# Attention layer with modulated norms: half of the scores in rounded matmuls, queries computed three units ahead

## The chip, the cores and the metric

One NeuronCore of a Trainium2 chip runs the whole layer in one launch. The metric is the device time in microseconds (us). Of the kernel before, three runs on the chip took 882.73, 883.12 and 883.13 us; their median, 883.12, is the time that the change is compared with. A further execution was profiled, and all rows below come from that one.

## The reference

The layer takes 16 sequences ("batches") of 256 tokens by 256 features, in float32, and a conditioning vector for each. Cut to what matters:

```python
x = hidden_states                                  # (16, 256, 256)
sa, ca, ga, sb, cb, gb = (silu(c) @ wmod) in six parts   # per batch; ga, gb kept away from 0
h = layernorm(x) * (1 + ca) + sa
x = x + ga * attention(h)
h = layernorm(x) * (1 + cb) + sb
x = x + gb * ffn(h)                                # router, top half of the tokens, 256 -> 1024 -> 256

def attention(h):                                  # 16 heads, rank 192 for queries, rank 64 for keys and values
    q = rmsnorm(h @ wq_a.T, qw) @ wq_b.T           # per head 128 plain + 64 rotary columns
    kv_c, k_pe = split(h @ wkv_a.T, [64, 64])
    k_nope, v = split(rmsnorm(kv_c, kw) @ wkv_b.T)
    qf, kf = concat(q_nope, rope(q_pe)), concat(k_nope, rope(k_pe))
    scores = where(causal, qf @ kf.T * SCALE, lowest)
    return (softmax(scores) @ v) @ wo.T
```

## The kernel before

**Stages.** A front (to about 86 us) normalises the tokens, projects them to the low-rank queries and keys of all 16 batches, and multiplies weights together so that a head's score is one product of depth 128: 64 latent rows and 64 rotary rows. Attention follows (to about 675 us), then the feed-forward part. Attention handles one batch after the other: batch 0 written out, batches 1 to 14 in a hardware loop (`Fori`), batch 15 written out.

**Units.** A batch has eight units p = 0 to 7, of two heads j = 0, 1 each; u = 8b + p counts them through. Since the mask is causal, the first query tile (128 queries) of a head meets 128 keys and the second one 256, so a head has 384 score columns, `SCORE`. In a unit TensorE does, in this order: `scores(p)` (L589: for each head a matmul of 128 columns and one of 256 in full float32, head j into bank 1+j), `turn_probs(p-2)` (L600: six transposes of finished probabilities into banks 3 and 4), `queries(p+2)` (L568 to L575: ten matmuls of 256 columns in the rounded float32 kind, `F32R`, into bank 0, the only bank for them), in units 1 and 5 `weigh` (L617: probabilities times latent values for four units), in units 2 and 6 a projection of twelve rounded matmuls, in units 3, 7 and 0, 4 one of six (L448 to L450). Where a product is to be more exact than one rounded factor allows, both factors are split into a high and a low part (`_hi`, `_lo`, high is rounded, low is what is left) and three rounded matmuls are added up: high x high, high x low, low x high (`three`, L448 to L450).

**The way of a unit's queries.** `queries` fills bank 0: latent rows for both heads in the first 256 columns, rotary rows in the others. DVE multiplies the rotary half by the cosine and copies it with its lanes swapped (`rotate`, L928, L929, raises `a_rot`); ACT waits for `a_rot` and copies the latent rows to `query` (`latent_rows`, L1305, L1306, raises `a_latq`). `a_latq` is what lets TensorE write bank 0 again. POOL multiplies by the sine and adds (`finish_rope`, L1544 to L1549, raises `a_query`), then `scores` of the unit can start. The buffer `query` has two places.

**The way of the scores.** DVE adds the mask and takes the row minimum (`masked`, L916 and L918, raises `a_masked`), ACT takes the exponentials with their sums (`exps`, L1316), DVE inverts the sums (`invert`, L944), POOL multiplies (`normalise`, L1559, raises `a_norm`), TensorE turns, and DVE and ACT copy a head each to `pt` (`keep_pt`, L937 and L1326). `split_o` (DVE, L948) and `round_o` (ACT) split the weighted latents, `split_q` (DVE, L900 and L904) and `round_q` the next batch's low-rank queries.

**What sets the order.** Each engine runs its own program, written out by hand: the function `attention` of each engine says in which order its steps stand in a unit. Engines wait for each other by counting semaphores (`wait_ge`). An engine does not pass a waiting instruction. DMAs are issued by SP's program. Nothing is planned by costs or by a scheduler.

## Time and profile before

| profiled execution | value |
|---|---|
| its own time / the span of its instructions | 883.48 us / 881.7 us |
| TensorE matmuls (PE) busy | 858.1 us, 97% |
| TensorE weight loads (PEld) | 782.6 us, 89% |
| POOL | 690.7 us, 78% |
| DVE | 630.6 us, 72% |
| ACT | 621.0 us, 70% |
| chain that ended last | PE 88%, POOL 4%, DVE 4% |
| of it by line | L589 18%, L617 10%, L448 to L450 10% each, L600 9% |

The share of busy time says how long an engine had an instruction in it; the chain is followed back from the last instruction, at each step to what released it. Engines are named PE, DVE, ACT, POOL and SP; a row of a timeline gives start, duration, engine, line, operation, and output <- inputs. An "x2" says how many instructions a row holds; "[0.98 <-PE bank L600]" is idle time just before it and what ended it.

### The profile page before, as it was taken

The numbers are of one execution on the slowest core, as the hardware profiler recorded it, in microseconds if no ns is written. First come the engines' busy times: TensorE is split into PE (matmuls) and PEld (weight loads), VectorE is DVE, ScalarE is ACT, GpSimd is POOL, SyncE is SP. The second block draws the span as 40 slices with busy tenths as digits, with TensorE's granted clock in tenths as the row PEclk, the third lists the DMA queues.
The fourth block names the chain that finished last, engine by engine and source line by source line (L and its number), as shares of the span: only waits on it lengthen the run. The fifth ranks groups of instructions, "written<-read, shape, count | busy, mean of one in ns | idle before, by whom it ended". The sixth has DMA issues, their size and how long they took to land.

```text
span 881.7 us, 23982 instructions
## 1 busy us (share of the span) xinstructions
PE 858.1 (97%) x6856; PEld 782.6 (89%) x6856; DVE 630.6 (72%) x2704; ACT 621.0 (70%) x2109; POOL 690.7 (78%) x890
## 2 busy tenths in 40 slices
PE   6999999999999999999999999999998999999997
PEld 4677789999899998999989999899987999999997
DVE  6887667676676766767667676676767787777875
ACT  3687778777777777777777777777766655566553
POOL 2888888888988889888898888988887276767663
PEclk9999999999999999999999999999999999999999
DMA  9801000000000000000000000000003012211111
GB/s 316 253 2 45 1 3 8 0 6 0 6 6 0 6 0 6 6 0 6 0 6 6 0 6 0 6 6 0 6 1 115 13 60 59 59 55 46 49 46 42
DMA packets 20159, 27.63 MB, mean 31 GB/s; under 512 B 2240, under 2 KB 16320, under 8 KB 19616
## 3 DMA queue, kind: packets, MB, share of 16 engines
q1 hardware_dynamic: 19040, 26.81, 9.6%
q10 hardware_dynamic: 1056, 0.41, 0.2%
q0 software_dynamic: 32, 0.03, 0.1%
q8 instruction: 14, 0.23, 0.1%
q14 instruction: 17, 0.14, 0.1%
HBM read 22.99 MB, written 4.26 MB: 31 GB/s over the span
## 4 chain that ended last, share of the span: by engine, by line
PE 88%; POOL 4%; DVE 4%; issue 1%; ACT 1%; ACTq 0%; POOLq 0%; DVEq 0%
PE bank L589 18%; PE bank L617 10%; PE bank L448 10%; PE bank L449 10%; PE bank L450 10%; PE bank L600 9%; PE bank L568 3%; PE bank L574 3%; PE bank L569 3%; PE bank L575 3%; PE bank L570 3%; PE bank L486 2%; POOL probs L1559 1%; PE bank L670 1%; POOL rms_r L1500 1%
## 5 line engine op out<-in xcount | busy, mean ns | idle before, releaser
L1559 POOL TENSOR_TENSOR probs<-probs,row_inv 128x256 f32<-128x256 f32 (+1 forms) x256 | 210.1, 842 | 30.2 <-DVE row_inv L944 22.3
L1316 ACT ACTIVATE probs<-scored,row_min 128x128 f32<-128x128 f32 (+1 forms) x512 | 226.1, 445 | 1.2
L1326 ACT ACTIVATE pt<-bank 128x384 f32<-128x384 f32 x128 | 63.1, 493 | 117.9 <-PE bank L600 117.9
L916 DVE CUSTOM_DVE_ANT_0 scored<-bank,mask_pad 128x128 f32<-128x128 f32 x256 | 73.4, 287 | 99.4 <-issue 88.8
L1547 POOL TENSOR_TENSOR query<-pe_rot,pe_cos 64x256 f32<-64x256 f32 x128 | 92.9, 726 | 31.9 <-ACT query L1306 26.6
L589 PE MATMUL bank<-key_t,query 128*128 (+2 forms) x512 | 108.6, 335 | 1.7 <-POOL query L1549 1.6
L918 DVE CUSTOM_DVE_ANT_0 scored<-bank,mask_pad 128x256 f32<-128x256 f32 x256 | 107.4, 420 | 0.0
L600 PE MATMUL bank<-ident,probs 128*128 128x128 f32 x768 | 105.7, 274 | 1.5 <-DVE pt L937 1.0
L600 PEld LDWEIGHTS bank<-ident,probs 128*128 128x128 f32 x768 | 90.2, 141 | 17.8 <-POOL probs L1559 5.9
L589 PE MATMUL bank<-key_sw,query 128*128 (+2 forms) x512 | 104.7, 327 | 0.0
L1549 POOL TENSOR_TENSOR query<-pe_rot,pe_cos 64x256 f32<-64x256 f32 x128 | 94.1, 735 | 10.1
L1544 POOL TENSOR_TENSOR pe_rot<-pe_rot,rope 128x256 f32<-128x256 f32 x128 | 94.1, 735 | 9.8 <-DVE pe_rot L929 7.2
L1316 ACT ACTIVATION_READ_ACCUMULATOR probs<-scored,row_min 128x1 f32 x512 | 96.8, 189 | 0.0
L617 PE MATMUL bank<-pt,lat_now 128*64 128x256 f32 (+1 forms) x1024 | 90.3, 329 | 0.0
L928 DVE TENSOR_TENSOR pe_cos<-bank,rope 128x256 f32<-128x256 f32 x128 | 54.4, 425 | 48.8 <-PE bank L575 34.5
L568 PE MATMUL bank<-q_hi,wq_hi 128*128 128x256 f32 x256 | 83.1, 324 | 1.7 <-ACT query L1306 1.7
L617 PEld LDWEIGHTS bank<-pt,lat_now 128*64 128x64 f32 x1024 | 64.1, 137 | 22.8
L589 PEld LDWEIGHTS bank<-key_sw,query 128*128 128x128 f32 x512 | 77.3, 191 | 6.6
L1048 DVE TENSOR_TENSOR act_lo<-act_full,act_hi 128x512 fp32r<-128x512 f32 x64 | 60.4, 946 | 22.0 <-ACT act_full L1440 21.6
L448 PE MATMUL bank<-wq_hl,act_hi 128*128 128x256 f32 x256 | 73.6, 288 | 2.6 <-DVE act_lo L1048 2.5
L589 PEld LDWEIGHTS bank<-key_t,query 128*128 128x128 f32 x512 | 67.5, 190 | 8.5 <-issue 5.3
L448 PE MATMUL bank<-wout_hi,o_hi 128*128 128x256 f32 x256 | 72.6, 284 | 1.6 <-DVE o_lo L948 1.6
(168 smaller groups left out, 2692.3 us busy)
## 6 DMA issues: line engine op xcount, KB each, us to landing
mod_h<-mod_rows SPq DMA_DIRECT2D x16, 256.0 KB, 3.5
out_x<-f_out SPq DMA_DIRECT2D x15, 256.0 KB, 2.2
x_sb<-in_L_attn_hidden_states SPq DMA_DIRECT2D x3, 1024.0 KB, 15.5
mod_g<-mod_rows SPq DMA_DIRECT2D x16, 128.0 KB, 2.9
gate_a<-mod_rows SPq DMA_DIRECT2D x16, 128.0 KB, 2.9
qn_t<-in_L_ffn_w SPq DMA_DIRECT2D x2, 1024.0 KB, 7.6
wqn_nat<-in_wqn_rows SPq DMA_DIRECT2D x1, 1536.0 KB, 14.5
wmod_late<-in_L_wmod SPq DMA_DIRECT2D x1, 1024.0 KB, 12.5
```

The source lines that it names most:

```text
L448: mm(out_ap, lh, rh, start=start, stop=False, **kw)
L449: mm(out_ap, ll, rh, start=False, stop=False, **kw)
L568: mm(dst[tile], wq_hi0[:, w[tile]], q_hi0[:, :], start=(tile == 0), stop=False, skip_group_check=True)
L589: last = mm(bank[1 + j][:, q0:q0 + n], query[:, p % 2, j * S + q0:j * S + q0 + P], key, start=(q0 == 0), stop=True, skip_group_check=True)
L600: last = nc.tensor.transpose(bank[3 + j][:, n * P:n * P + P], probs[:, p % 2, j, n * P:n * P + P], ident[:, :])
L617: last = mm(bank[5 + i // 2][64 * j:64 * j + 64, (i % 2) * S + S - n:(i % 2) * S + S], lat_now[:, k * KL:k * KL + KL], pt[:, i, j, c0:c0 + ...
L918: v.tensor_tensor_reduce(out=o[:, P:SCORE], in0=s[:, P:SCORE], in1=mask_pad[:, :], scale=-SCALE, scalar=3.0e38, op0=ALU.add, op1=ALU.min, ...
L1316: last = a(probs[:, p % 2, j, c], scored[:, p % 2, j, c], ACT.Exp, scale=-1.0, bias=row_min[:, p % 2, n:n + 1], accum_out=row_sum[:, p % 2 ...
L1544: g.tensor_tensor(pe_rot[:, p % 2, :], pe_rot[:, p % 2, :], rope[:, S:2 * S], ALU.mult).then_inc(pool_step, 1)
L1547: g.tensor_tensor(query[0:64, p % 2, S:2 * S], pe_rot[0:64, p % 2, :], pe_cos[0:64, p % 2, :], ALU.add).then_inc(pool_step, 1)
L1549: g.tensor_tensor(query[64:128, p % 2, 0:S], pe_rot[64:128, p % 2, :], pe_cos[64:128, p % 2, :], ALU.add).then_inc(a_query, 1)
L1559: last = g.tensor_tensor(part, part, inv[:, :, t:t + 1].broadcast_to([P, 2, n]), ALU.mult)
```

## The change

- **Scores.** Of each head the first query tile stays a full float32 matmul (`near_scores`, 128 columns). The second tile's 256 columns are computed by three rounded matmuls (`far_scores`) from `late_hi`, `late_lo` (the second tile of the queries, split) and `key_hi`, `key_lo` (the batch's keys, split). They stand behind `turn_probs`.
- **Lead.** `queries` is issued three units ahead, behind `far_scores` and, in units 1 and 5, behind `weigh`. `query` has four places (the fourth over `mod_g`, whose first two loads on SP now wait for the last scores), and POOL's `finish_rope` and ACT's `latent_rows` go two units ahead.
- **ACT.** New: `round_late` in every unit and `round_key` twice a batch. `latent_rows` stands first in units 0, 3, 4 and 7 and in batch 0, and behind `keep_pt` in units 1, 2, 5 and 6. `swap_key` and `round_q` move.
- **DVE.** New: `split_late` in every unit, ahead of `rotate`, and `split_key` twice a batch. `keep_pt` goes to the front, `masked` is called head by head.
- **POOL.** `normalise` ahead of `finish_rope`.
- **Front.** The second batch's transposes and projection come earlier, DVE's `modulation(0)` stands ahead of its `shift`, and the queries of units 0, 1 and 2 are computed one step of the front earlier than those of 0 and 1 were.

The diff, cut to its core (buffers, SP, TensorE, DVE):

```diff
+        pe_cos, pe_rot = pe_both[:, :, 0, :], pe_both[:, :, 1, :]
+        query_n = sb("query_n", [P, 3, 2 * S], F32, a_ctx)
+        query = [query_n[:, n, :] for n in range(3)] + [query_3[:, :]]
...
+            sp.wait_ge(a_score, 2 * NP * B)
+            for slot in range(2):
+                load_g(slot, slot)
...
-            def scores(b, p, first=False):
+            def near_scores(b, p, first=False):
 
                 u = NP * b + p
                 pe.wait_ge(a_query, u + 1)
+                pe.wait_ge(a_latq, u + 1)
...
-                        last = mm(bank[1 + j][:, q0:q0 + n], query[:, p % 2, j * S + q0:j * S + q0 + P], key,
-                                  start=(q0 == 0), stop=True, skip_group_check=True)
+                    key = (key_t[:, bass.ds(b * S, P)], key_sw[:, bass.ds((b % 2) * S, P)])[j]
+                    mm(bank[1 + j][:, 0:P], query[p % 4][:, j * S:j * S + P], key, start=True, stop=True, skip_group_check=True)
+
+            def far_scores(b, p):
+
+                u = NP * b + p
+                pe.wait_ge(a_late, u + 1)
+                if p == 0:
+                    pe.wait_ge(k_split, 2 * (b + 1))
+                for j in range(2):
+                    cols = bass.ds((b % 2) * 2 * S + j * S, S)
+                    last = three(bank[1 + j][:, P:SCORE], (late_hi[:, p % 2, j, :], late_lo[:, p % 2, j, :]),
+                                 (key_hi[:, cols], key_lo[:, cols]), False, True, skip_group_check=True)
                     last.then_inc(a_score, 1)
...
-                    scores(b, p, first and p == 0)
+                    near_scores(b, p, first and p == 0)
                     if first and p == 0:
                         turn_q(B - 1)
                         turn_k(B - 1)
                     if not first or p >= 2:
                         turn_probs(*before(b, p, 2))
-                    if p + 2 < NP:
-                        queries(b, p + 2)
-                    elif not last:
-                        queries(b + 1, p + 2 - NP)
+                    far_scores(b, p)
                     if p % 4 == 1 and (not first or p >= 5):
                         weigh(*group(b, p, 5))
+                    if p + 3 < NP:
+                        queries(b, p + 3)
+                    elif not last:
+                        queries(b + 1, p + 3 - NP)
...
+                if 1 <= b < B - 2:
                     turn_x(b + 2)
                 project_x(b + 1, 0)
                 project_x(b + 1, 1)
+                if b == 0:
+                    turn_x(b + 2)
                 if b < 2:
                     modulation(b)
...
+            def split_key(b, half):
+
+                dve.wait_ge(k_hi_done, 2 * b + half + 1)
+                src = (key_t[:, bass.ds(b * S, S)], key_sw[:, bass.ds((b % 2) * S, S)])[half]
+                cols = bass.ds((b % 2) * 2 * S + half * S, S)
+                v.tensor_tensor(key_lo[:, cols], src, key_hi[:, cols].bitcast(F32), ALU.subtract).then_inc(k_split, 1)
+
+            def split_late(b, p):
 
                 u = NP * b + p
-                if not isinstance(b, int) or u >= 2:
+                dve.wait_ge(a_late_hi, u + 1)
+                src = query[p % 4].rearrange("p (j n) -> p j n", j=2)[:, :, P:S]
+                v.tensor_tensor(late_lo[:, p % 2, :, :], src, late_hi[:, p % 2, :, :].bitcast(F32), ALU.subtract).then_inc(a_late, 1)
...
-                    masked(b, p)
+                    if p == 5 and not last:
+                        split_q(b + 1, 0)
+                    if not first or p >= 2:
+                        keep_pt(*before(b, p, 2))
                     if first and p == 0:
                         keep_k(B - 1)
-                    if not first or p >= 1:
-                        invert(*before(b, p, 1))
-                    if p == 5 and not first:
-                        gate(b - 1, 1)
+                    if p == 5 and not last:
+                        split_q(b + 1, 1)
+                    masked(b, p, 0)
                     if p % 4 in (2, 3) and (not first or p >= 6):
                         split_o(*group(b, p, 4 + p % 4), p % 4 - 2)
-                    if not first or p >= 2:
-                        keep_pt(*before(b, p, 2))
-                    if p + 2 < NP:
-                        rotate(b, p + 2)
+                    masked(b, p, 1)
+                    if p + 1 < NP:
+                        split_late(b, p + 1)
                     elif not last:
-                        rotate(b + 1, p + 2 - NP)
+                        split_late(b + 1, 0)
+                    if p % 4 == 1:
+                        invert(b, p)
+                    if p + 3 < NP:
+                        rotate(b, p + 3)
+                    elif not last:
+                        rotate(b + 1, p + 3 - NP)
                     if last and p == 0:
...
+                    if p in (3, 4) and not last:
+                        split_key(b + 1, p - 3)
+                    if p % 4 != 1:
+                        invert(b, p)
                     if last and p == NP - 1:
                         normed2(1)
                         low_w(0)
                         low_w(1)
-
-                    if p == 4 and not first:
```

and DVE's front, ACT and POOL:

```diff
             for b in range(B):
+                if b == 1:
...
+            def round_late(b, p):
+
+                u = NP * b + p
+                act.wait_ge(a_query, u + 1)
+                act.wait_ge(a_latq, u + 1)
+                if not isinstance(b, int) or u >= 2:
+                    act.wait_ge(a_score, 2 * (u - 1))
+                src = query[p % 4].rearrange("p (j n) -> p j n", j=2)[:, :, P:S]
+                a(late_hi[:, p % 2, :, :], src, ACT.Copy).then_inc(a_late_hi, 1)
+
             def latent_rows(b, p):
 
                 u = NP * b + p
                 act.wait_ge(a_rot, u + 1)
-                if not isinstance(b, int) or u >= 2:
-                    act.wait_ge(a_score, 2 * (u - 1))
+                if not isinstance(b, int) or u >= 4:
+                    act.wait_ge(a_score, 2 * (u - 3))
                 src = bank[0]
-                a(query[0:64, p % 2, 0:S], src[0:64, 0:S], ACT.Copy)
-                a(query[64:128, p % 2, S:2 * S], src[64:128, 0:S], ACT.Copy).then_inc(a_latq, 1)
+                a(query[p % 4][0:64, 0:S], src[0:64, 0:S], ACT.Copy)
+                a(query[p % 4][64:128, S:2 * S], src[64:128, 0:S], ACT.Copy).then_inc(a_latq, 1)
...
-                        latent_rows(b, p + 1)
-                    elif not last:
-                        latent_rows(b + 1, 0)
+                    if p % 4 in (0, 3) or first:
+                        if p + 2 < NP:
+                            latent_rows(b, p + 2)
+                        elif not last:
+                            latent_rows(b + 1, p + 2 - NP)
...
+                    if p + 1 < NP:
+                        round_late(b, p + 1)
+                    elif not last:
+                        round_late(b + 1, 0)
                     exps(b, p, 0)
-                    if p in (0, 4) and not last:
-                        swap_key(b + 1, p // 4)
-                    if p == 5 and not last:
+                    if p in (0, 1) and not last:
+                        swap_key(b + 1, p)
+                    if p == 4 and not last:
                         round_q(b + 1, 0)
+                    exps(b, p, 1)
+                    if p == 4 and not last:
                         round_q(b + 1, 1)
-                    exps(b, p, 1)
+                    if p == 1 and not last:
+                        for half in range(2):
+                            round_key(b + 1, half)
                     if last and p >= NP - 2:
                         act.wait_ge(a_qgen, NP * B)
                         act.wait_ge(ld_ffn[0], 16)
...
-                    if p + 1 < NP:
-                        finish_rope(b, p + 1)
-                    elif not last:
-                        finish_rope(b + 1, 0)
                     if not first or p >= 1:
                         normalise(b, p - 1) if p else normalise(b - 1, NP - 1)
+                    if p + 2 < NP:
+                        finish_rope(b, p + 2)
+                    elif not last:
```

Left out here: new buffers and semaphores, `round_key`, the rest of the front (`latent_rows(0, 0)`, `finish_rope(0, 0)` one step earlier, and these of unit 1 ahead of attention). `three(out, (a_hi, a_lo), (b_hi, b_lo), ...)` is as before.

TensorE at the start of unit 2 in the loop, before: scores, transposes, then the queries of unit 4, which wait for `a_latq` of unit 3.

```order
L586 ISA [waits a_query]
L589 MATMUL bank<-key_t,query 128x128 [waits a_masked]
L589 MATMUL bank<-key_t,query 128x256
L589 MATMUL bank<-key_sw,query 128x128 [waits a_masked]
L589 MATMUL bank<-key_sw,query 128x256
L600 MATMUL bank<-ident,probs 128x128 [waits a_pt_even,a_norm]
L600 MATMUL bank<-ident,probs 128x128 x2
L600 MATMUL bank<-ident,probs 128x128 [waits a_pt_odd]
L600 MATMUL bank<-ident,probs 128x128 x2
L564 REGISTER_ALU
L568 MATMUL bank<-q_hi,wq_hi 128x256 [waits a_latq]
```

The same place now, from the transposes on: behind them stand the far scores (L468 to L470), and behind these the queries of unit 5, which wait for `a_latq` of unit 4. Right ahead of the piece stand the near scores, and ahead of these the queries of unit 4.

```order
L632 MATMUL bank<-ident,probs 128x128 [waits a_pt_even,a_norm]
L632 MATMUL bank<-ident,probs 128x128 x2
L632 MATMUL bank<-ident,probs 128x128 [waits a_pt_odd]
L632 MATMUL bank<-ident,probs 128x128 x2
L468 MATMUL bank<-key_hi,late_hi 128x256 [waits a_late]
L469 MATMUL bank<-key_hi,late_lo 128x256
L470 MATMUL bank<-key_lo,late_hi 128x256
L468 MATMUL bank<-key_hi,late_hi 128x256
L469 MATMUL bank<-key_hi,late_lo 128x256
L470 MATMUL bank<-key_lo,late_hi 128x256
L584 REGISTER_ALU
L590 MATMUL bank<-q_hi,wq_hi 128x256 [waits a_latq]
```

Between two sets of queries there is now only one unit's scores and transposes; the weighting (L649 in the new numbering) has moved ahead of the first of the two sets.

ACT in unit 2, before: the latent rows first, then rounding the weighted latents, the copy of the batch's latents, and the copy of the turned probabilities.

```order
L1301 REGISTER_ALU
L1303 REGISTER_ALU [waits a_rot]
L1305 ACTIVATE query<-bank 64x256 [waits a_score]
L1306 ACTIVATE query<-bank 64x256
L1338 REGISTER_ALU
L1340 REGISTER_ALU [waits a_pv]
L1341 ACTIVATE o_hi<-bank 128x512 [waits a_out]
L1330 REGISTER_ALU
L1334 ISA [waits a_pv]
L1334 ACTIVATE lat_now<-lat 128x128
L1326 ACTIVATE pt<-bank 128x384 [waits a_pv,a_ptr]
```

ACT in unit 2 now: the latent rows (L1392, L1393) stand last of these, with the rounding of the late queries (L1383) behind them.

```order
L1428 ACTIVATE o_hi<-bank 128x512 [waits a_out]
L1417 REGISTER_ALU
L1421 ISA [waits a_pv]
L1421 ACTIVATE lat_now<-lat 128x128
L1413 ACTIVATE pt<-bank 128x384 [waits a_pv,a_ptr]
L1388 REGISTER_ALU
L1392 ACTIVATE query_n<-bank 64x256 [waits a_score,a_rot]
L1393 ACTIVATE query_n<-bank 64x256
L1381 REGISTER_ALU [waits a_latq,a_query]
L1383 ACTIVATE late_hi<-query 128x256 [waits a_score]
```

The latent rows moved from the head of the unit to the place behind the copy of `pt`, which waits for TensorE's transposes (`a_ptr`).

DVE in unit 3, before, from the second head's masked scores to the rotation.

```order
L787 MEMSET spare 128x1 [waits a_score]
L916 ISA scored,row_min<-bank,mask_pad 128x128
L916 ISA row_min 128x1
L918 ISA scored,row_min<-bank,mask_pad 128x256
L918 ISA row_min 128x1
L944 RECIPROCAL row_inv<-row_sum 128x4 [waits a_norm,a_exp]
L947 REGISTER_ALU
L948 TENSOR_TENSOR o_lo<-bank,o_hi 128x512 [waits a_ohi]
L937 COPY pt<-bank 128x384 [waits a_pv,a_ptr]
L924 REGISTER_ALU
L928 TENSOR_TENSOR pe_cos<-bank,rope 128x256 [waits a_query,a_qgen]
L929 STREAM_SHUFFLE pe_rot<-bank 128x256
```

DVE in unit 3 now, from the split of the weighted latents to the rotation (L978, L979).

```order
L998 TENSOR_TENSOR o_lo<-bank,o_hi 128x512 [waits a_ohi]
L963 REGISTER_ALU
L824 MEMSET spare 128x1 [waits a_score]
L966 ISA scored,row_min<-bank,mask_pad 128x128
L966 ISA row_min 128x1
L968 ISA scored,row_min<-bank,mask_pad 128x256
L968 ISA row_min 128x1
L956 TENSOR_TENSOR late_lo<-query_n,late_hi 128x256 [waits a_late_hi]
L974 REGISTER_ALU
L978 TENSOR_TENSOR pe_both<-bank,rope 128x256 [waits a_query,a_qgen]
L979 STREAM_SHUFFLE pe_both<-bank 128x256
```

The split of the weighted latents moved in between the two heads, and the low part (L956), which waits for ACT's rounding, stands right ahead of the rotation.

## Rows read from the trace of the kernel before

**Rows 1.** Table of stretches: stretch, us, five engines' busy (instructions), PEclk, DMA, GB/s.
```profile
160.00:600.00 440.00, 440.00 (x3635) 402.82 (x3634) 302.94 (x1537) 339.88 (x1197) 378.46 (x491) 1.00 0.01 4
```
**Rows 2.** Timeline of TensorE, one unit: start, us, engine, line, op, out<-in.
```profile
338.00 0.82 PE L589 MATMUL bank<-key_t,query 128*128 x4
338.65 0.82 PE L589 MATMUL bank<-key_sw,query 128*128 x4
339.31 0.82 PE L600 MATMUL bank<-ident,probs 128*128 128x128 f32 x6
339.88 0.36 PE L568 MATMUL bank<-q_hi,wq_hi 128*128 128x256 f32 x1
340.08 0.28 PE L569 MATMUL bank<-q_hi,wq_lo 128*128 128x256 f32 x1
...
341.15 0.28 PE L448 MATMUL bank<-wout_hi,o_hi 128*128 128x256 f32 x1
...
341.86 0.82 PE L589 MATMUL bank<-key_t,query 128*128 x4
```
**Rows 3.** Timeline of TensorE, four units: first row, and first of the fifth.
```profile
333.32 0.92 PE L589 MATMUL bank<-key_t,query 128*128 x4
...
351.78 0.92 PE L589 MATMUL bank<-key_t,query 128*128 x4
```
**Rows 4.** Timeline of TensorE from 338.5 on: passes of the scores still running.
```profile
338.22 0.60 PE L589 MATMUL bank<-key_t,query 128*128 x2
```
**Rows 5.** Timeline of ACT in the same unit.
```profile
337.79 0.38 ACT L1305 ACTIVATE query<-bank 64x256 f32<-64x256 f32 x1
338.18 0.38 ACT L1306 ACTIVATE query<-bank 64x256 f32<-64x256 f32 x1
...
340.16 0.49 ACT L1326 ACTIVATE pt<-bank 128x384 f32<-128x384 f32 x1 [0.98 <-PE bank L600]
340.55 0.39 ACT L1316 ACTIVATE probs<-scored,row_min 128x128 f32<-128x128 f32 x1
```
**Rows 6.** Timeline of DVE in the same unit.
```profile
338.86 0.29 DVE L916 CUSTOM_DVE_ANT_0 scored<-bank,mask_pad 128x128 f32<-128x128 f32 x1 [1.20 <-issue]
...
339.52 0.28 DVE L916 CUSTOM_DVE_ANT_0 scored<-bank,mask_pad 128x128 f32<-128x128 f32 x1
...
340.07 0.17 DVE L944 RECIPROCAL row_inv<-row_sum 128x4 f32<-128x4 f32 x1
340.16 0.66 DVE L948 TENSOR_TENSOR o_lo<-bank,o_hi 128x512 fp32r<-128x512 f32 x1
340.74 0.55 DVE L937 COPY pt<-bank 128x384 f32<-128x384 f32 x1
341.35 0.42 DVE L928 TENSOR_TENSOR pe_cos<-bank,rope 128x256 f32<-128x256 f32 x1
...
341.70 0.45 DVE L929 STREAM_SHUFFLE pe_rot<-bank 128x256 f32<-128x256 f32 x1
```
**Rows 7.** Timeline of all engines where queries wait for latent rows, near 84 us.
```profile
83.80 0.38 ACT L1306 ACTIVATE query<-bank 64x256 f32<-64x256 f32 x1
...
84.23 0.39 PE L568 MATMUL bank<-q_hi,wq_hi 128*128 128x256 f32 x1 [1.21 <-ACT query L1306]
```
**Rows 8.** Timeline of DVE, splits of the next batch's queries, 219 to 226.
```profile
220.78 0.41 DVE L900 TENSOR_TENSOR q_lo<-qn_t,q_hi 128x256 fp32r<-128x256 f32 x1
221.88 1.09 DVE L904 TENSOR_TENSOR q_lo<-qn_t,q_hi 64x128 fp32r<-64x128 f32 x2 [0.69 <-ACT q_hi L1286]
```
**Rows 9.** Timeline of POOL: normalising in batch 0 and in the loop.
```profile
97.73 1.61 POOL L1559 TENSOR_TENSOR probs<-probs,row_inv 128x256 f32<-128x256 f32 x2
...
101.73 1.61 POOL L1559 TENSOR_TENSOR probs<-probs,row_inv 128x256 f32<-128x256 f32 x2
...
220.27 1.81 POOL L1559 TENSOR_TENSOR probs<-probs,row_inv 128x256 f32<-128x256 f32 x2
```
**Rows 10.** Timeline of DVE near 24 us, in the front.
```profile
24.77 0.22 DVE L826 SCALAR_TENSOR_TENSOR tok_shift<-tok_mean,tok_rstd 128x8 f32<-128x8 f32 x1 [2.25 <-POOL tok_rstd L1482]
```

125 lines of the change are left out of this document (84 added, 41 removed).

## The prediction, made before the changed kernel ran

> **What bounds the kernel now.** I read the table of stretches first. From 160 to 600 us, twelve turns of the loop over batches, TensorE is busy for all 440.00 us, and the others are not: POOL 378, ACT 340, DVE 303 [rows 1]. So in this stage the time is TensorE's own work, and every other engine has spare time: 61 us for POOL (14%), 100 for ACT, 137 for DVE. Then the timeline of TensorE, to see what a unit (two heads) costs. Starts are what counts, since the printed ends overlap the next instruction. One unit runs from 338.00 to 341.86: scores 338.00 to 339.31 (1.31), turning of the probabilities 0.57, ten matmuls for coming queries 339.88 to 341.15 (1.27), half a projection 0.71 [rows 2]. Four units with weighting and projection run from 333.32 to 351.78, 18.46 us [rows 3].
>
> **What the change takes away.** One head's scores are two matmuls of two passes each: the first starts at 338.00, the third pass (the first of 256 columns) at 338.22, the other head at 338.65 [rows 2, 4]. So the 128-column matmul takes 0.22 and the 256-column one 0.43. The 256-column one goes for three matmuls of the rounded kind and the same width, whose price is in the trace: L569 starts at 340.08, and 9 of them fill 340.08 to 341.15, 0.119 each [rows 2]. Per unit: 2 x 0.43 = 0.87 goes, 6 x 0.119 = 0.71 comes, 0.16 is saved. The first rounded matmul behind full ones takes 0.20 instead of 0.12 (339.88 to 340.08) [rows 2]; that extra 0.08 is paid once per unit before and after, now by the scores and no longer by the queries. Bounds on the 0.16: 0.08 if the new ones pay an entry of their own, 0.24 if they don't. In the units of batches 1 to 15, less the last two, where TensorE has no queries to compute and waits for DVE anyway, 118 x 0.16 = -18.9 us.
>
> **What it adds on the path.** The queries have one bank. The next ten matmuls wait until DVE has rotated the last ones and ACT has copied their latent rows. Before, the weighting stood behind the queries of unit 1 or 5, and covered this. Now the queries stand behind the weighting, and ahead of the next queries there is only 0.44 (near scores) + 0.57 (turning) + 0.08 + 0.71 (far scores) = 1.80. Call the end of those queries 0. TensorE's transposes end at 1.01. ACT in unit 2 or 6 now copies the turned probabilities ahead of the latent rows: it starts 0.28 behind the transposes (339.88 to 340.16) and takes 0.39, so 1.68; the latent rows start 0.39 apart and the second takes 0.38, so 2.45 [rows 2, 5]. The rotation isn't late: DVE starts 0.21 behind TensorE (338.65 to 338.86) and the rotation takes 0.80 (341.35 to 341.70, and 0.45), so it ends at 1.01 [rows 2, 6]. TensorE restarts 0.05 behind the copy (83.80 + 0.38 = 84.18, then 84.23) [rows 7], and I let its first matmul pay the entry of 0.08 again. So it stands from 1.80 to 2.50 and loses 0.08 more: 0.78. This happens in units 2 and 6 of batches 1 to 14 and unit 2 of batch 15, 29 times: +22.6 us. Batch 0 copies latent rows first, and there the same chain ends at 1.01 + 0.05 + 0.77 + 0.05 = 1.88, beside 1.80: nearly nothing. Bounds: 0.08 if latent rows could go as early as that, 1.2 if ACT is still in exponentials at 1.29; in the trace it has stood idle for 0.98 ahead of this copy [rows 5], and the added work is about 0.35 a unit, so I stay at 0.78. Behind the waiting matmuls stand the projection and the next unit, on TensorE; nobody waits for these on the other engines by this much.
>
> **Units 3 to 4 and 7 to 0.** DVE's low part now stands ahead of the rotation. From the end of the first head's far scores in unit 3: 0.21 to DVE, masked scores 0.55, o_lo 0.58, masked 0.55, low part 0.35 (like the product at 341.35), rotation 0.80, to ACT 0.05, ACT 0.77, to TensorE 0.05: 3.91 [rows 5, 6]. TensorE's own way to the same place: 0.36 + 1.19 + 0.71 + 0.44 + 0.57 + 0.79 = 4.06. Margin 0.15. The low part has two inputs in SBUF, and the trace shows what such an instruction costs beside POOL: the two L904, of 128 columns each, took 1.09 together, while L900, as wide as both, took 0.41 and the POOL pair that it ran into 1.81, where such a pair takes 1.61 alone [rows 8, 9]. So the low part costs 0.35 to 1.09, +0 to +0.74. I take +0.2, nearer to L900, which has the low part's very shape: a wait of 0.05 and the entry of 0.08, 0.13 x 30 = +3.9 us (units 0 and 4 of 15 batches). Bounds: 0, and (0.74 - 0.15 + 0.08) x 30 = 20.
>
> The Trainium skill (GPSIMD Engine Reference, section Key points) says that POOL shares its SBUF interfaces with VectorE and that they are in each other's way where a VectorE instruction has two SBUF inputs. The trace agrees, by the 1.09 and the 1.81 above. By this rule every one of the 128 low parts of queries and 32 of keys can meet POOL; without it the 0.13 would be 0.
>
> **The other additions.** ACT: one 128x256 rounding per unit and two per batch, 8 x 0.35 + 0.7 = 3.5 us of a batch of 37; its spare time there is 8.4 (100 of 440) [rows 1]. DVE: 8 low parts and 2 of keys, 3.5 to 9 of 11.4 spare. POOL: the same instructions, two units ahead. Cost nothing else while these covers hold. The score banks: the first head's masked scores end 0.76 behind its far scores, the next near scores come 2.2 behind: hidden. The two mod_g loads now stand on SP behind the last scores instead of early; POOL's first gating in the feed-forward stage is the first to want them: nothing, and if it isn't hidden, a wait of a few us once. The 0.1 with which the kind of matmul changes around the weighting moves from one side to the other: nothing.
>
> **Before the loop.** Two terms give time back. At the start DVE waited 2.25 for POOL's tok_rstd [rows 10], with the copy of mod_nat behind it; the second batch's projection and that copy now come ahead of it, which I put at -1.5 (0 to -2.3, the wait that was there). In batch 0 units are paced by POOL, 97.73 to 101.73, 4.00 each [rows 9], against 1.31 + 0.57 + 1.27 = 3.15 of TensorE. Its first rotation work is now one step of the front earlier and the later ones never wait for the queries: -1.8 (0 to -3). Units 5 to 7 of batch 0 give 3 x 0.16 = -0.5.
>
> **The sum.** -18.9 + 22.6 + 3.9 - 1.5 - 1.8 - 0.5 = +3.8. The profiled execution took 883.48 us (span 881.7), 0.36 above the median 883.12 of the runs, so 883.5 + 3.8 = 887.
>
> **Rivals.**
> 1. The loop breaks even and the front decides. The low part never meets POOL in units 3 and 7 (+0), and the front gives all that its waits allow (-2.3 - 3.0 - 0.5). Then -18.9 + 22.6 - 5.8 = -2.1, 881 us. For it: the margin of 0.15 is there without POOL, and L900 took 0.41. Against: POOL is busy 86% of the time. It decides when the two early terms give over 3.7 - 0.5 = 3.2 us.
> 2. Every low part meets POOL. 20 in place of 3.9, and the rest as above: 903 us. For it: L904. Against: L900.
> 3. The change doesn't cost a wait at all, since I misplace what frees the bank. 883.5 - 18.9 - 3.8 = 861. For it: only that the rows show no wait of this kind in the loop today. Against: the order of both engines, and one bank.
> A clock change is none: TensorE has its full 2.4 GHz (1.00) throughout [rows 1].
>
> **Chances.** Forecast 0.45, rival 1 0.28, rival 2 0.20, rival 3 0.07. About 0.2%, 1.8 us, is what can be told from no change here: faster is under 881.3, slower above 884.9. Rival 3, half of rival 1 and a little of the forecast's lower tail are faster: 0.24; a third of rival 1 and some of the forecast: 0.18; slower 0.58. The range leaves out rival 3 and the far end of rival 2: 875 to 899. The forecast's own is 883 to 892.
>
> **What would show it.** In the new trace: far scores at 0.119 each and near ones in 0.44; in units 2 and 6 the first query matmul idle 0.7 behind ACT's second latent copy, and none such behind the weighting; in units 0 and 4 the same wait short or missing; low parts between 0.41 and 0.9; POOL's pairs at 1.6 to 1.8; the loop's batch at 36.92 - 1.28 + 1.56 + 0.26 = 37.5 against 2 x 18.46 = 36.9. I am wrong if TensorE stays busy without a gap in the loop, if the wait in units 2 and 6 is under 0.5, or if the waits are for a_late, a_masked or POOL.

## The result and the profile after

The changed kernel takes 901.75 us (median of four runs, 900.12 to 903.09) against 882.92 for the kernel before (882.00 to 883.13, a fourth run now with the three): ratio 1.021, interval 1.0197 to 1.0223. The forecast was 887 and slower; slower it is, but by five times the forecast amount and outside the range, which ended at 899. The profiled execution took 903.09, its span is 901.2, 19.5 more than before.

Table of stretches of the changed kernel, as [rows 1] (PE, PEld, DVE, ACT, POOL busy, clock):

```profile
160.00:600.00 440.00, 426.50 (x3726) 397.42 (x3725) 354.99 (x1617) 384.18 (x1284) 379.92 (x478) 1.00 0.01 3
...
685.00:690.00 5.00, 1.25 (x11) 1.05 (x9) 1.60 (x7) 2.02 (x5) 2.68 (x4) 0.94 1.05 379
690.00:695.00 5.00, 4.61 (x21) 4.61 (x22) 3.83 (x12) 3.95 (x12) 2.49 (x3) 0.50 0.28 94
695.00:700.00 5.00, 4.03 (x22) 3.74 (x20) 3.65 (x6) 0.00 (x0) 3.62 (x4) 0.54 0.01 3
```

TensorE is no longer busy throughout: 13.5 us of the 440 are gaps. And near 690 there is a stretch of 5 us in which it hardly works, followed by ten at about half the clock.

**Where the 19.5 us are.** The starts of the 32 weightings serve as marks. The first one is in unit 5 of batch 0. The first comes at 109.39 before and 108.58 now: -0.8. From there 29 intervals take 534.3 and 548.0: +13.7. The last two, from unit 1 of batch 15 on, take 38.4 (19.44 + 18.96) and 45.0 (19.30 + 25.69): +6.6. What follows the last start takes 199.6 in both.

**The loop.** TensorE in unit 6 of a batch, timeline, and ACT beside it; compare [rows 2, 5]:

```profile
339.52 0.38 PE L611 MATMUL bank<-key_t,query_n 128*128 x2
339.96 0.82 PE L632 MATMUL bank<-ident,probs 128*128 128x128 f32 x6
340.54 0.36 PE L468 MATMUL bank<-key_hi,late_hi 128*128 x1
340.74 0.28 PE L469 MATMUL bank<-key_hi,late_lo 128*128 x1
...
342.02 0.38 PE L590 MATMUL bank<-q_hi,wq_hi 128*128 128x256 f32 x1 [0.53 <-ACT query_n L1393]
...
340.82 0.49 ACT L1413 ACTIVATE pt<-bank 128x384 f32<-128x384 f32 x1 [0.16 <-PE bank L632]
341.21 0.37 ACT L1392 ACTIVATE query_n<-bank 64x256 f32<-64x256 f32 x1
341.58 0.38 ACT L1393 ACTIVATE query_n<-bank 64x256 f32<-64x256 f32 x1
```

Near scores take 0.44, transposes 0.58, six far ones 0.80 (to 341.33), and then TensorE stands 0.69 until 342.02, 0.06 behind the end of ACT's second copy. (The row prints 0.53, since the printed end of the last far matmul lies 0.16 behind the place where a next one would start.) Unit 2 has the same numbers. The order on ACT is as in the diff: the copy of pt, then the latent rows. DVE's rotation, which the latent rows wait for too, ends at 341.07, only 0.14 before they start. So in unit 6 two things are late at once.

The low part in units 3 and 7, timeline of DVE and POOL:

```profile
329.01 0.73 POOL L1657 TENSOR_TENSOR query_n<-pe_both 64x256 f32<-64x256 f32 x1
329.10 0.93 DVE L956 TENSOR_TENSOR late_lo<-query_n,late_hi 128x256 fp32r<-128x256 f32 x1
...
347.64 0.74 POOL L1650 TENSOR_TENSOR pe_both<-pe_both,rope 128x256 f32<-128x256 f32 x1
348.12 0.54 DVE L956 TENSOR_TENSOR late_lo<-query_n,late_hi 128x256 fp32r<-128x256 f32 x1
```

It took 0.93 where an add of POOL had begun 0.09 earlier, and 0.54 where POOL's instruction had begun 0.48 earlier. In both cases it ended 0.28 behind the end of POOL's. The same holds for the low parts between 160 and 600 us that began while POOL had 0.15 or more of an instruction left: 70 of 71, with lengths of 0.47 to 0.97, end 0.28 behind POOL's instruction (the one exception began within 0.01 of POOL's). The others take 0.42. So the length of a low part is given by how much of POOL's instruction is left when it starts. The long one in unit 3 makes the rotation behind it late, and with it unit 4; e4 and e10 below test this. Unit 0 has one of 0.96 as well, for which nothing on the path waits.

All units by the starts of TensorE's instructions, means over the nine to eleven batches between 200 and 600 us (worked out; us). "End" is the last interval between two weightings, "time" the median of the runs. e1 to e16 are the experiments of the next section.

| kernel | u0 | u1 | u2 | u3 | u4 | u5 | u6 | u7 | batch | end | time |
|---|---|---|---|---|---|---|---|---|---|---|---|
| before | 3.87 | 6.04 | 4.68 | 3.85 | 3.87 | 5.99 | 4.68 | 3.86 | 36.85 | 18.96 | 882.9 |
| changed | 3.80 | 5.94 | 5.20 | 3.79 | 4.08 | 5.94 | 5.21 | 3.86 | 37.81 | 25.69 | 901.75 |
| e1 | 3.80 | 5.93 | 4.73 | 3.79 | 3.86 | 5.94 | 5.35 | 3.87 | 37.28 | 24.32 | 893.79 |
| e3 | 3.92 | 6.62 | 5.31 | 3.78 | 3.79 | 7.37 | 5.31 | 3.87 | 39.97 | 26.29 | 932.93 |
| e4 | 3.80 | 5.93 | 5.20 | 3.79 | 3.70 | 5.93 | 5.20 | 3.87 | 37.44 | 24.88 | 895.57 |
| e5 | 3.80 | 6.56 | 4.73 | 3.79 | 3.98 | 5.94 | 4.90 | 3.85 | 37.54 | 24.41 | 897.49 |
| e6 | 4.13 | 5.94 | 5.20 | 3.79 | 4.08 | 5.94 | 5.20 | 3.85 | 38.12 | 25.01 | 907.10 |
| e8 | 3.81 | 6.50 | 4.73 | 3.79 | 3.98 | 5.93 | 4.91 | 3.90 | 37.54 | 20.43 | 894.29 |
| e9 | 3.96 | 6.09 | 5.20 | 3.85 | 3.86 | 6.09 | 5.20 | 3.95 | 38.19 | 23.56 | 905.09 |
| e10 | 3.81 | 5.93 | 5.20 | 3.78 | 3.71 | 5.93 | 5.20 | 3.85 | 37.40 | 25.19 | 896.56 |
| e11 | 3.86 | 5.94 | 4.73 | 3.78 | 3.92 | 6.01 | 4.91 | 3.86 | 37.01 | 20.44 | 887.35 |
| e12 | 3.98 | 5.93 | 4.73 | 3.78 | 3.88 | 6.15 | 4.92 | 3.85 | 37.22 | 20.43 | 889.62 |
| e13 | 3.83 | 5.94 | 4.56 | 3.79 | 3.90 | 6.01 | 4.75 | 3.85 | 36.62 | 20.42 | 881.39 |
| e14 | 3.82 | 5.94 | 4.57 | 3.79 | 3.89 | 6.01 | 4.74 | 3.87 | 36.62 | 20.97 | 880.70 |
| e15 | 3.82 | 5.93 | 4.56 | 3.79 | 3.85 | 6.00 | 5.54 | 3.86 | 37.37 | 21.11 | 891.09 |
| e16 | 3.84 | 5.93 | 4.56 | 3.79 | 3.96 | 5.98 | 4.75 | 3.86 | 36.67 | 20.98 | 882.04 |

**The end.** DVE's gating, SP's issues (its queue) and what waits for them, timeline:

```profile
680.61 0.41 DVE L1006 TENSOR_TENSOR gated<-bank,gate_a 128x256 f32<-128x256 f32 x1
681.18 0.33 SPq L417 DMA_DIRECT2D gate_a<-mod_rows  x1
681.79 0.40 SPq L423 DMA_DIRECT2D qn_t<-in_L_ffn_w  x1
...
687.98 1.15 ACT L1487 ACTIVATE wq_hi<-qn_t 128x512 fp32r<-128x512 f32 x2 [3.49 <-DMA qn_t<-in_L_ffn_w]
689.04 0.58 ACT L1428 ACTIVATE o_hi<-bank 128x512 fp32r<-128x512 f32 x1
689.65 0.69 DVE L998 TENSOR_TENSOR o_lo<-bank,o_hi 128x512 fp32r<-128x512 f32 x1 [2.92 <-ACT o_hi L1428]
690.39 0.58 PE L468 MATMUL bank<-wout_hi,o_hi 128*128 128x256 f32 x1 [4.14 <-DVE o_lo L998]
690.77 0.41 PE L469 MATMUL bank<-wout_hi,o_lo 128*128 128x256 f32 x1
690.99 0.41 PE L470 MATMUL bank<-wout_lo,o_hi 128*128 128x256 f32 x1
```

The same places of the kernel before:

```profile
661.94 0.39 DVE L956 TENSOR_TENSOR gated<-bank,gate_a 128x256 f32<-128x256 f32 x1
662.49 0.33 SPq L401 DMA_DIRECT2D gate_a<-mod_rows  x1
663.10 0.40 SPq L407 DMA_DIRECT2D qn_t<-in_L_ffn_w  x1
```

There this gating stood ahead of the copy of pt in unit 5. Now it stands behind the inverse of unit 5, which waits for exponentials, and behind a variance. SP issues the load of the feed-forward weights only when the gating is done. That is 18.7 us later than before, of which 12.8 is what the kernel had lost by then: measured from the weighting in unit 5 of batch 15, the load is issued at 0.0 before and 5.9 now. ACT stands 3.49 for the weights with the rounding of the weighted latents behind it, DVE for that, and TensorE 4.14 for DVE. After the pause matmuls start 0.21 apart and not 0.12: the granted clock is 0.50, the lower of its two levels, until near 700.

### The profile page after: what moved, and what is told of

Same layout as the page of the kernel before. It is cut to its first block, busy times and chain, and to the rows that moved or that the text cites. A ratio compares the mean times of both kernels' runs of the same rounds, so it can differ in the third digit from the quotient of the medians.

```text
span 901.2 us, 25468 instructions
## 1 busy us (share of the span) xinstructions
PE 857.4 (95%) x7112; PEld 793.0 (88%) x7112; DVE 717.6 (80%) x2864; ACT 693.7 (77%) x2269; POOL 707.6 (79%) x890
## 4 chain that ended last, share of the span: by engine, by line
PE 72%; DVE 9%; issue 8%; ACT 4%; POOL 3%; DMA 1%; DVEq 1%; ACTq 0%; SPq 0%; POOLq 0%
PE bank L468 11%; PE bank L469 11%; PE bank L470 10%; PE bank L649 8%; PE bank L632 7%; PE bank L611 5%; PE bank L590 4%; PE bank L506 3%; PE bank L592 3%; PE bank L591 3%; PE bank L596 3%; PE bank L597 3%; ACT query_n L1393 2%; POOL probs L1667 1%; ACT probs L1403 1%
## 5 line engine op out<-in xcount | busy, mean ns | idle before, releaser
L1667 POOL TENSOR_TENSOR probs<-probs,row_inv 128x256 f32<-128x256 f32 (+1 forms) x256 | 211.5, 847 | 53.3 <-DVE row_inv L994 38.2
L987 DVE COPY pt<-bank 128x384 f32<-128x384 f32 x128 | 70.4, 550 | 42.5 <-PE bank L632 41.2
L1650 POOL TENSOR_TENSOR pe_both<-pe_both,rope 128x256 f32<-128x256 f32 x128 | 101.7, 795 | 0.3 <-DVE pe_both L979 0.2
L590 PE MATMUL bank<-q_hi,wq_hi 128*128 128x256 f32 x256 | 80.8, 316 | 20.1 <-ACT query_n L1393 17.1
L649 PE MATMUL bank<-pt,lat_now 128*64 128x256 f32 (+1 forms) x1024 | 90.3, 329 | 0.0
L649 PEld LDWEIGHTS bank<-pt,lat_now 128*64 128x64 f32 x1024 | 64.1, 137 | 22.8
L1655 POOL TENSOR_TENSOR query_n<-pe_both 64x256 f32<-64x256 f32 x96 | 73.5, 766 | 12.3 <-POOL pe_both L1650 9.2
L468 PE MATMUL bank<-key_hi,late_hi 128*128 (+1 forms) x256 | 82.7, 323 | 0.0
L468 PE MATMUL bank<-wout_hi,o_hi 128*128 128x256 f32 x256 | 75.7, 296 | 5.3 <-DVE o_lo L998 5.3
L590 PEld LDWEIGHTS bank<-q_hi,wq_hi 128*128 128x128 f32 x256 | 47.9, 187 | 36.0 <-ACT query_n L1393 29.1
L1657 POOL TENSOR_TENSOR query_n<-pe_both 64x256 f32<-64x256 f32 x96 | 72.8, 759 | 7.5
L468 PE MATMUL bank<-wq_hl,act_hi 128*128 128x256 f32 x256 | 73.6, 288 | 2.6 <-DVE act_lo L1105 2.5
L468 PE MATMUL bank<-h_hi,wq_hi 128*128 128x256 f32 x256 | 73.3, 286 | 1.0 <-DVE h_lo L1100 1.0
L469 PE MATMUL bank<-h_hi,wq_lo 128*128 128x256 f32 x256 | 73.0, 285 | 0.0
```

Source lines behind the costliest of these rows:

```text
L468: mm(out_ap, lh, rh, start=start, stop=False, **kw)
L469: mm(out_ap, ll, rh, start=False, stop=False, **kw)
L590: mm(dst[tile], wq_hi0[:, w[tile]], q_hi0[:, :], start=(tile == 0), stop=False, skip_group_check=True)
L649: last = mm(bank[5 + i // 2][64 * j:64 * j + 64, (i % 2) * S + S - n:(i % 2) * S + S], lat_now[:, k * KL:k * KL + KL], pt[:, i, j, c0:c0 + ...
L1650: g.tensor_tensor(pe_rot[:, p % 2, :], pe_rot[:, p % 2, :], rope[:, S:2 * S], ALU.mult).then_inc(pool_step, 1)
L1655: g.tensor_tensor(query[p % 4][0:64, S:2 * S], pe_rot[0:64, p % 2, :], pe_cos[0:64, p % 2, :], ALU.add).then_inc(pool_step, 1)
```

## The experiments

All are the changed kernel with the edit shown, cut to its core. They were timed in rounds with the kernel before, whose median was 882.67 (e1 to e4), 882.79 (e5 to e8), 883.03 (e9 to e12) and 883.71 (e13 to e16).

**e1: latent rows first on ACT in every unit.**

```diff
-                    if p % 4 in (0, 3) or first:
+                    if True:
                         if p + 2 < NP:
                             latent_rows(b, p + 2)
...
-                    if p % 4 in (1, 2) and not first:
-                        if p + 2 < NP:
-                            latent_rows(b, p + 2)
-                        elif not last:
-                            latent_rows(b + 1, p + 2 - NP)
```

> The changed kernel, with ACT's copy of the latent rows ahead of everything else in every unit (in the change it stands behind the copy of pt in units 1, 2, 5 and 6 of a batch). Theory A, from the trace of the changed kernel: in units 2 and 6 TensorE stands 0.69 us for this copy and pays 0.11 more for its first query matmul, 0.80 a time, 29 times = 23.2 us. With the copy first it ends 1.88 behind the queries, TensorE is there at 1.80, so 0.1 to 0.2 is left: 18 to 20 us less than the changed kernel, about 882 to 884. Rival B: the bank's true last reader is DVE's rotation (the copy only follows it): nothing, 900 to 902. Rival C: rounding the weighted latents on ACT now stands 0.77 later, o_lo ends near 3.1 and the projection waits 0.2 to 0.4 for it: 10 to 15 us less, 887 to 892, with a wait of the projection for o_lo in units 2 and 6.

Measured 893.79: 8.0 less. That is more than B's nothing and less than A or C had. Unit 2 falls from 5.20 to 4.73: TensorE's wait ahead of the queries is gone but for 0.15, and 0.18 has come back from the last queries into the projection, which now waits for o_lo, as C says. Unit 6 does not fall at all. Timeline of e1, units 5 and 6:

```profile
331.14 0.87 DVE L937 TENSOR_TENSOR q_lo<-qn_t,q_hi 128x256 fp32r<-128x256 f32 x1
332.40 1.32 DVE L941 TENSOR_TENSOR q_lo<-qn_t,q_hi 64x128 fp32r<-64x128 f32 x2
336.33 0.18 DVE L994 RECIPROCAL row_inv<-row_sum 128x4 f32<-128x4 f32 x1 [0.92 <-ACT probs L1403]
336.54 0.42 DVE L978 TENSOR_TENSOR pe_both<-bank,rope 128x256 f32<-128x256 f32 x1
...
338.29 0.39 PE L590 MATMUL bank<-q_hi,wq_hi 128*128 128x256 f32 x1 [0.52 <-ACT query_n L1393]
```

In unit 5 DVE first splits the next batch's queries, both beside POOL (0.87 and 1.32; before, 0.41 and 1.09, [rows 8]; the changed kernel has the same 0.87 and 1.32). That delays masked scores, exponentials, the inverse and, behind it, the rotation. So the 0.69 of unit 6 had two causes, and taking one away left the other; e11 takes both away.

**e2: DVE's gating of batch 14 ahead of the masked scores of unit 5, batch 15 alone.**

```diff
+                    if last and p == 5:
+                        gate(b - 1, 1)
                     masked(b, p, 0)
...
-                    if p in (4, 5) and not first:
+                    if (p == 4 or p == 5 and not last) and not first:
                         gate(b - 1, p - 4)
```

> The changed kernel, with one instruction moved in batch 15 alone: DVE's second gating of batch 14 stands ahead of the masked scores of unit 5 instead of behind the inverse of unit 5 and the variance. Theory A: this gating releases on SP the last gate_a load and behind it the load of the feed-forward weights, and ACT stood 3.49 us for these in unit 6. Gating would come near 675 instead of 680.6, the weights land near 682 instead of 688, ACT has no wait, TensorE's wait of 4.14 shrinks to about 1 and its clock stays at 1.00: 6 to 7 us less than the changed kernel, 894.5 to 896. Rival B: the wait is DVE's own order (the split of the weighted latents between the two heads), the weights only happen to be late too: at most 1 us less.

Measured 900.80, 1.0 less. The total is B's, the trace of this step is A's: the load was issued at 676.3 instead of 681.8, ACT did not wait for it, TensorE's 4.14 became 1.13, and the end went from 25.69 to 22.56. But a wait of 3.24 appeared one step on, and behind it, against A, the clock fell again:

```profile
688.63 0.18 DVE L994 RECIPROCAL row_inv<-row_sum 128x4 f32<-128x4 f32 x1 [1.06 <-ACT probs L1405]
688.97 1.73 DVE L1085 TENSOR_SCALAR h_n<-x_sb,f_rstd,f_shift 128x256 f32<-128x256 f32 x2
693.09 0.58 PE L468 MATMUL bank<-h_hi,wq_hi 128*128 128x256 f32 x1 [3.24 <-DVE h_lo L1102]
```

DVE has the inverse of unit 7, which waits for exponentials, ahead of the normed rows of the feed-forward part. In the kernel before, it stood behind them. (The two profiled spans differ by 3.4 us and the medians by 1.0: the runs of the changed kernel scatter over 3 us, and its profiled one is the slowest.)

**e3: the weighting back behind the queries in units 1 and 5.**

```diff
-                    if p % 4 == 1 and (not first or p >= 5):
-                        weigh(*group(b, p, 5))
                     if p + 3 < NP:
                         queries(b, p + 3)
                     elif not last:
                         queries(b + 1, p + 3 - NP)
+                    if p % 4 == 1 and (not first or p >= 5):
+                        weigh(*group(b, p, 5))
```

> The changed kernel, with the weighting back behind the queries in units 1 and 5 (queries still three units ahead, behind the far scores). Theory A: then 2.75 us of weighting stand between the queries of unit 1 and those of unit 2, and the wait of 0.80 in units 2 and 6 goes, as in the run with the latent rows first; ahead of the queries of unit 1 stand 1.80 and half a projection (0.71) = 2.51 against a copy at 2.45 or less, so no new wait over 0.1: 20 to 23 us less, 879 to 882. Rival B: ACT's order in unit 1 makes the wait reappear there (its key roundings and copies are in units 1): 5 to 12 us less, 890 to 897, with TensorE's wait for the copy in units 1 or 5.

Measured 932.93: 31 more, where both theories had less. Far scores and wait of units 2 and 6 stay at 1.48 together, and those of units 1 and 5 rise from 0.88 to 1.48 and 2.23. So a weighting behind the queries does not cover the wait of unit 2. The copy of the latent rows stands behind the copy of pt, and this behind the transposes of the same unit, so that the next queries come 1.48 behind the transposes whatever was done before the unit. In units 1 and 5 of the changed kernel the weighting ahead of the queries hides exactly this. The further 0.75 of unit 5 was not followed up.

**e4: the low part as a plain copy** (this leaves out the subtraction).

```diff
-                v.tensor_tensor(late_lo[:, p % 2, :, :], src, late_hi[:, p % 2, :, :].bitcast(F32), ALU.subtract).then_inc(a_late, 1)
+                v.tensor_copy(late_lo[:, p % 2, :, :], src).then_inc(a_late, 1)
```

> The changed kernel, with the low part of the late queries written as a plain copy of the query (one input instead of two; the subtraction of the high part is left out, the output of the instruction has the same size and place). Theory A: the low part took 0.93 us in unit 3, where POOL's add ran beside it, and 0.54 in unit 7; this made the rotation late, and TensorE stood 0.39 in unit 4. With one input it takes 0.35 whatever POOL does: the wait in unit 4 goes, 15 x 0.39 = 5.8 us less, 895 to 897, and low parts are alike in all units. Rival B: DVE's work ahead of it (o_lo, masked scores) makes the rotation late, not POOL: 1 to 2 us less, 900 to 901. The wait of 0.69 in units 2 and 6 is the same by both.

Measured 895.57, 6.2 less, with unit 4 from 4.08 to 3.70: the wait of unit 4 is the low part's, as A says. A's other half fell: a copy does not take the same everywhere. Timeline of e4:

```profile
266.00 0.29 DVE L956 CAST late_lo<-query 128x256 fp32r<-128x256 f32 x1
...
277.29 1.61 POOL L1667 TENSOR_TENSOR probs<-probs,row_inv 128x256 f32<-128x256 f32 x2 [0.16 <-POOL query_n L1657]
278.00 1.05 DVE L956 CAST late_lo<-query_n 128x256 fp32r<-128x256 f32 x1
...
289.08 0.73 POOL L1657 TENSOR_TENSOR query_n<-pe_both 64x256 f32<-64x256 f32 x1
289.47 0.50 DVE L956 CAST late_lo<-query_n 128x256 fp32r<-128x256 f32 x1
```

It took 0.29 where POOL's instruction had 0.11 left, and 1.05 and 0.50 where it had more; these two end 0.15 us after POOL's instruction does, and so do all longer ones between 160 and 600 us. The Trainium skill (SBUF — State Buffer, section SBUF: two separate sides) calls the interface that both use an exclusive lock: whoever starts first has it for a whole instruction and the other waits, also where DVE has one input but runs in a fast mode with two ports. The ends fit this, here and in the changed kernel; no run here shows the mode itself.

**e5 and e6: the rotation ahead of the inverse in unit 5**, with e1's order (e5) and alone (e6).

```diff
-                    if p % 4 == 1:
+                    if p == 1:
                         invert(b, p)
                     if p + 3 < NP:
                         rotate(b, p + 3)
                     elif not last:
                         rotate(b + 1, p + 3 - NP)
+                    if p == 5:
+                        invert(b, p)
```

> The changed kernel with the latent rows first in every unit (as in the first of these runs) and, in unit 5, DVE's rotation ahead of the inverse, which stood 0.93 us for the exponentials. Theory A, from the trace with the latent rows first: the wait is gone in unit 2 and stays in unit 6, because the rotation of unit 5 starts only when the exponentials of unit 5 are done, and these are late because DVE splits the next batch's queries in unit 5 (0.87 and 1.32 us). With the rotation ahead of the inverse the wait in unit 6 goes as well: 0.7 x 14 = 10 us less than with latent rows first, 882.5 to 885, a batch of 36.4 to 36.7. Rival B: masked scores and low part make the rotation late, not the inverse: at most 2 us less, 891.5 to 893.5.

> The changed kernel with DVE's rotation ahead of the inverse in unit 5 and nothing else moved. Theory A: in units 2 and 6 the copy of the latent rows stands behind the copy of pt, which ends 1.68 behind the queries, so the copy ends at 2.45 whenever the rotation was done: the wait of 0.69 stays in both, 0 to 1 us less, 900.5 to 902. Rival B: the rotation is what the copy waits for in unit 6 (in the trace it ends 0.14 ahead of it): 8 to 10 us less, about 892.

e5 took 897.49, 3.7 more than e1, and e6 907.10, 5.4 more than the changed kernel. Both times lie above every case. In e5 unit 6 falls, though by less than A had (5.35 to 4.90), but unit 1 rises to 6.56: TensorE's transposes wait there for POOL. In e6 units 2 and 6 keep 5.20, as A says, but unit 0 rises from 3.80 to 4.13, which neither theory had. Rows of e5, then of e6:

```profile
235.24 1.79 POOL L1664 TENSOR_TENSOR probs<-probs,row_inv 128x256 f32<-128x256 f32 x2 [0.59 <-POOL query_n L1654]
235.33 0.80 DVE L956 TENSOR_TENSOR late_lo<-query_n,late_hi 128x256 fp32r<-128x256 f32 x1
237.08 0.88 PE L632 MATMUL bank<-ident,probs 128*128 128x128 f32 x6 [0.40 <-POOL probs L1664]
```
```profile
311.66 0.73 POOL L1652 TENSOR_TENSOR pe_both<-pe_both,rope 128x256 f32<-128x256 f32 x1
311.71 0.96 DVE L956 TENSOR_TENSOR late_lo<-query_n,late_hi 128x256 fp32r<-128x256 f32 x1
```

In e6 POOL's work of the following units has shifted, and the low part of unit 7, 0.54 in the changed kernel, meets an instruction of POOL at its start and takes 0.96: a second wait of the kind of unit 4. So an inverse a little later on DVE goes with 5 us more, by way of POOL. That e5's unit 1 is late by the same shift is likely; it was not isolated.

**e7: both moves at the end** (e2's gating, and the inverse of unit 7 behind the normed rows and two splits). **e8: e5 and e7 together.**

```diff
-                    if p % 4 != 1:
+                    if p % 4 != 1 and not (last and p == NP - 1):
                         invert(b, p)
                     if last and p == NP - 1:
                         normed2(1)
                         low_w(0)
                         low_w(1)
+                        invert(b, p)
```

> The changed kernel with two moves in batch 15 alone: DVE's gating of batch 14 ahead of the masked scores of unit 5 (as in the second run), and the inverse of unit 7 behind the normed rows and two splits of weights of the feed-forward part. Theory A: with the gating alone TensorE's wait of 4.14 shrank to 1.13, but 3.24 came back ahead of the first matmul of the feed-forward part, since DVE stood for the exponentials of unit 7 with the normed rows and the weights' split behind it. With both the second wait is about 1, and the clock stays at 1.00: 6 to 7 us less than the changed kernel, 894.5 to 896, last interval between two weightings 19 to 20 instead of 25.69. Rival B: the low part of unit 7 and the copy order on ACT hold the end as well, the wait only moves on: 0 to 2 us less.

> The changed kernel with all of these moves: latent rows first in every unit, rotation ahead of the inverse in unit 5, gating ahead of the masked scores of unit 5 in batch 15, inverse of unit 7 last. Theory A: the causes add up, 8 us (latent rows first) + 10 (unit 6) + 6.5 (end) = 24.5 less than the changed kernel, 876 to 879, and so faster than the kernel before (882.7). Rival B: they share one slack and do not add up: 882 to 888, no faster than before.

e7 took 897.91, 3.8 less by the medians and 5.6 by the spans of the profiled executions. The end is 20.43, the clock 1.00 throughout:

```profile
687.10 0.39 PE L468 MATMUL bank<-wout_hi,o_hi 128*128 128x256 f32 x1 [1.13 <-DVE o_lo L998]
690.94 0.39 PE L468 MATMUL bank<-h_hi,wq_hi 128*128 128x256 f32 x1 [1.07 <-DVE h_lo L1103]
693.82 0.41 PE L632 MATMUL bank<-ident,probs 128*128 128x128 f32 x2 [1.18 <-DVE pt L987]
```

So A's mechanism is right, and its size is short of the 6 to 7 us of A: the end lost 5.3 of the 6.7 that it had gained. Most of these 5.3 are the clock's. From the first of the matmuls that wait for o_lo in unit 7 to the last weighting, TensorE took 11.17 in the changed kernel, 0.97 of it waiting, and 8.93 here, 2.25 of it waiting: the same work took 10.20 at the lower clock and 6.68 at the full one, about 3.5 more. The waits themselves give only about 1.7.

e8 took 894.29, more than both theories had; its units are nearly those of e5, its end is that of e7.

**e9: far scores in full float32, no rounding and no low part.**

```diff
-                    last = three(bank[1 + j][:, P:SCORE], (late_hi[:, p % 2, j, :], late_lo[:, p % 2, j, :]),
-                                 (key_hi[:, cols], key_lo[:, cols]), False, True, skip_group_check=True)
+                    last = mm(bank[1 + j][:, P:SCORE], query[p % 4][:, j * S + P:j * S + S], key, start=False, stop=True, skip_group_check=True)
```

> The changed kernel with the far scores as one full float32 matmul of 256 columns per head at the same place, and so without the rounding (ACT) and low part (DVE) of the late queries; order, lead and buffers stay as changed. This is the new order alone. Theory A, by the units of the changed kernel: 8 x 0.16 = 1.28 us of a batch come back, the waits of units 2 and 6 stay at 2.45 - 1.88 = 0.6 each, the wait of unit 4 (0.39) and the small ones of unit 0 go with the low part. Batch 36.85 + 1.2 = 38.0 to 38.1 against 37.81, 903 to 906 in all. So the new order alone costs 20 to 23 us against before, and the rounded scores give back about 3. Rival B: what slows the changed kernel is the longer chain through ACT's rounding and DVE's low part; without them it is 885 to 892.

Measured 905.09, in A's window; a batch takes 38.2. The new order and lead cost 22 us; the rounded scores give 3 of them back. In units 0, 1 and 5, where no queries wait, the rounded scores save 0.16, 0.16 and 0.15. Units 2 and 6 take 5.20 either way: what TensorE saves there, it waits longer for ACT. (The keys' rounding was left in.)

**e10: the rotation ahead of the low part in units 3 and 7.**

```diff
+                    def low():
+                        if p + 1 < NP:
+                            split_late(b, p + 1)
...
+                    if p % 4 != 3:
+                        low()
...
                         rotate(b + 1, p + 3 - NP)
+                    if p % 4 == 3:
+                        low()
```

> The changed kernel with DVE's rotation ahead of the low part in units 3 and 7, nothing else moved. Theory A: the low part of unit 3 met POOL's add and took 0.93, the rotation behind it was 0.39 late. With the rotation at 329.1 instead of 329.95 in the trace, the wait of unit 4 goes, and the low part falls into POOL's pause behind it and takes about 0.42 to 0.55, ready before the far scores of unit 4: 4 to 6 us less than the changed kernel, 896 to 898. Rival B: the low part then is what the far scores wait for, 0.2 to 0.4 in unit 4: within 1.5 us of the changed kernel, 900.5 to 903.

Measured 896.56, as A says: unit 4 falls to 3.71, and its far scores do not wait. With e4 this shows that the wait of unit 4 was the long low part ahead of the rotation.

**e11: latent rows first, both moves at the end, and the split of the next queries behind the masked scores of unit 5. e12: the same with e10's move.**

```diff
-                    if p == 5 and not last:
-                        split_q(b + 1, 0)
...
-                    if p == 5 and not last:
-                        split_q(b + 1, 1)
...
                     masked(b, p, 1)
+                    if p == 5 and not last:
+                        split_q(b + 1, 0)
+                        split_q(b + 1, 1)
```

> The changed kernel with latent rows first, the two moves at the end (gating, last inverse) and DVE's split of the next batch's queries behind the masked scores of unit 5 instead of around the copy of pt ahead of them. Theory A: with latent rows first the wait stayed at 0.75 in unit 6 alone, because this split makes masked scores, exponentials, inverse and rotation of unit 5 late. Moved behind, it is covered by the weighting, and the wait in unit 6 is under 0.2: batch 36.6 to 36.8, 893.8 - 8 - 5 = 879 to 883. Rival B: TensorE's queries in unit 5 then wait for the split, and POOL gets the inverse late: batch 37.2 or more, 887 to 892.

> The same as the run before it with the rotation ahead of the low part in units 3 and 7 as well. Theory A: another 0.2 a batch, 3 us, 876 to 880, faster than the kernel before (882.8). Rival B: the waits only change places, as with the rotation ahead of the inverse: within 2 us of the run before it.

e11 took 887.35: 6.4 less than e1, of which the end is 4. The time is in B's window, the batch of 37.01 between the theories. Unit 6 falls from 5.35 to 4.91, so the split was the second cause of its wait; 0.23 of standing is left. e12 took 889.62 with a batch of 37.22: what helped alone (e10) costs 2.3 here. Its far scores in units 0 and 4, which wait for the low part, now come 0.16 later behind the transposes, and 0.14 is added to the queries of unit 5. The waits change places, as B says, at slightly more than B's 2 us.

**e13: e11 with the rounding of the weighted latents ahead of the latent rows in units 2 and 6.**

```diff
+                    if p % 4 == 2 and (not first or p >= 6):
+                        round_o(*group(b, p, 4 + p % 4), p % 4 - 2)
...
                             latent_rows(b, p + 2)
...
-                    if p % 4 in (2, 3) and (not first or p >= 6):
+                    if p % 4 == 3 and (not first or p >= 7):
                         round_o(*group(b, p, 4 + p % 4), p % 4 - 2)
```

> The run e11 (latent rows first, split of the next queries behind the masked scores of unit 5, two moves at the end; 887.35) with ACT's rounding of the weighted latents ahead of the latent rows in units 2 and 6. Theory A: in e11 the projection of units 2 and 6 starts 0.10 late for o_lo, since ACT rounds 0.77 later; the rounding takes 0.60 and has ended before the rotation, so it costs the latent rows nothing. 0.2 to 0.3 us of a batch, 3 to 4 in all: 883 to 884.5. Rival B: the rounding pushes the latent rows back, the queries wait instead: within 1 of e11.

Measured 881.39 (ratio to before 0.9976, interval 0.9966 to 0.9985): 6.6 less than e11 when each is held against the runs of the kernel before in its own round, more than A hoped. The batch is 36.62, under the 36.85 of before: unit 2 is at 4.56, its waits gone but for 0.05 and the slower first query matmul.

**e14: o_lo ahead of the masked scores in units 6 and 7 of batch 15. e15: also the rotation ahead of the low part in unit 5. e16: e14 with the low part of units 3 and 7 between the masked scores.**

The three moves, one after the other:

```diff
+                    if last and p >= 6:
+                        split_o(*group(b, p, 4 + p % 4), p % 4 - 2)
                     masked(b, p, 0)
```
```diff
+                    if p != 5 or last or first:
+                        low()
...
                         rotate(b + 1, p + 3 - NP)
+                    if p == 5 and not last and not first:
+                        low()
```
```diff
+                    if p % 4 == 3:
+                        if p + 1 < NP:
+                            split_late(b, p + 1)
...
                     masked(b, p, 1)
```

> The run e13 with, in batch 15 alone, DVE's split of the weighted latents ahead of the first head's masked scores in units 6 and 7. Theory A: these units have no queries to compute, so TensorE stood 1.13 for o_lo in each; o_lo comes 0.55 + 0.2 earlier and both waits shrink to under 0.4: 1 to 2 us less than e13. Rival B: the masked scores come later, so the probabilities and the rows for the feed-forward part do: nothing.

> The run e14 with DVE's rotation ahead of the low part in unit 5 of the loop. Theory A: in e11 DVE had in unit 5 q_lo 0.98 + 1.63 and the low part 0.92, all beside POOL (0.41, about 0.55 and 0.42 where POOL stands), and the rotation started 0.4 late; ahead of the low part it is on time, the 0.23 and 0.07 of unit 6 go and the far scores of unit 6 wait 0.1 to 0.2 for the low part instead: 1 to 3 us less than e14. Rival B: the low part is then what is late: no gain or 1 to 3 us more.

> The run e14 with the low part of units 3 and 7 between the two heads' masked scores, ahead of the second. Theory A: what a low part costs is decided by whether POOL runs at that moment; here it stands beside other instructions of POOL and moves the second head's exponentials by its length. If it falls in POOL's pause, 2 us less than e14; if it meets POOL again, 0 to 3 us more. Rival B: contention does not matter, order on DVE does: the rotation stands where it stood and the time is that of e14 within 0.5.

e14 took 880.70 (ratio to before 0.9974, interval 0.9964 to 0.9983), no different from e13, as B says. Of the two waits of 1.13 for o_lo one fell to 0.21, but the wait ahead of the feed-forward part rose from 1.05 to 2.01:

```profile
673.55 0.51 PE L468 MATMUL bank<-h_hi,wq_hi 128*128 128x256 f32 x1 [2.01 <-DVE h_lo L1104]
```

e15 took 891.09, 10 more than e14 and much beyond B. The low part of unit 5 now starts late and takes 1.01. In unit 6 the far scores wait for it, and unit 6 rises to 5.54 and the batch to 37.37:

```profile
336.53 1.01 DVE L956 TENSOR_TENSOR late_lo<-query_n,late_hi 128x256 fp32r<-128x256 f32 x1
337.60 0.39 PE L468 MATMUL bank<-key_hi,late_hi 128*128 x1 [0.79 <-DVE late_lo L956]
```

e16 took 882.04, 1.3 more than e14. Near scores of unit 4 take 0.17 more, but its far scores wait 0.09 less, and the batch differs by 0.05 only; in the profiled executions 0.9 of the difference lies ahead of the first weighting. So e16 does not decide between A's bad case and B.

## Why the prediction missed

- **Price of the scores** (-0.16 a unit): right. Near and far scores take 0.44 + 0.79 now against 1.31, and the queries 1.18 against 1.27; e9 shows it by itself, 0.15 to 0.16 in units 0, 1 and 5.
- **Wait in units 2 and 6** (0.78): right in size, 0.69 of standing and 0.11 of a slower first matmul. Right too that ACT's order is the path. Wrong was the sentence that the weighting had covered it: in e3 the weighting is back behind the queries and the wait stays, in e1 ACT's order is back and the wait of unit 2 goes but for 0.15. And the lower bound of 0.08 "if latent rows could go as early as that" was reached in neither unit: in unit 2 another 0.18 came back ahead of the projection, and in unit 6 the rotation was as late (e1). I took the rotation's time (1.01) from before, where the split of the next queries stands at the end of unit 5. The diff puts it at the head, and the prediction has no term for that. In the changed kernel the late rotation costs nothing by itself (e6 makes it earlier, and unit 6 stays at 5.20), so the size of the term came out right with half of its cause unseen.
- **Units 3 to 4 and 7 to 0** (0.13 each): the term was mis-sized. The low part took 0.93 in unit 3 and 0.54 in unit 7, against 0.55 in the sum. Unit 4 loses 0.39, 0.28 of standing and 0.11 of a slower first matmul. A further 0.10 in the near scores of unit 0, and 0.08 and 0.16 in the projections of units 3 and 7, stand in the trace; their cause was not isolated. That is 0.73 a batch against 0.26. Rival 2, every low part beside POOL at the full price, was half true: it is one unit of the two, fixed by when POOL's instruction starts, and e4, e6 and e10 show that it is this. The price was inside its bounds; I chose the wrong one. The time measured lies within 2 us of rival 2's 903, but that is luck: the loop gave a good third of rival 2's extra, and the end, which rival 2 does not have, gave most of the rest.
- **The loop in sum:** 29 intervals +13.7 against -18.9 + 22.6 + 3.9 = +7.6.
- **The end** (nothing): +6.6, the step that put the time outside the range. The prediction looked at the moved mod_g loads and not at the moved gating, and it said that there is no clock change. I did not follow which of SP's issues stands behind `a_gated`: the load of the weights. Then ACT, DVE and TensorE stand in turn (4.14), and the clock falls, which is about 3.5 of the 6.6 in the profiled execution (e7); the mean clock of the four runs was 0.994 to 0.998, so this part differs from run to run. The order of the inverse of unit 7 was missed as well.
- **The front and batch 0** (-3.8): -0.8. The term of -1.5 was given for a wait of DVE for tok_rstd; that wait is still there, 2.45 now ([rows 10] had 2.25), and attention starts at 86.71 against 86.50. In batch 0 POOL's units became longer, 4.18 to 4.59 apart against 4.00 [rows 9], since its products beside low parts take 0.91 to 0.98 instead of 0.73.

3.0 (front) + 6.1 (loop) + 6.6 (end) = 15.7, which is what lies between +3.8 and +19.5.

Still open: why e5 moves POOL's delay into unit 1; where the rest of e13's 6.6 us against e11 comes from (units 2 and 6, where the rounding was moved, give 0.33 of the 0.39 a batch, some 5 us); and what keeps the end at 20.4 against 18.96. In e13 TensorE stands there 0.70 for POOL's probabilities, twice 1.13 for o_lo (twice 0.80 before), 1.05 for the first rows of the feed-forward part (1.08) and 1.20 for a copy of pt (0.98); no run takes these apart.

## What to carry to other kernels

Where an instruction moves, follow the semaphore that it raises to the last waiter in every queue, that of the loads included: a gating of 0.4 us held a load of weights, three engines stood for it in turn, and the clock fell. A wait that two producers cause goes only when both are early, so ask for the second before pricing the cure. And where two engines share an interface, a moved instruction changes who meets whom some units later; the same move gave 5 us alone (e10) and cost 2 in other company (e12), so each order has to be timed as a whole.

## What the hardware showed

- A subtraction of two 128x256 inputs on DVE took 0.42 at its shortest. Where it began while POOL was at an instruction with more than 0.15 left, it ended 0.28 behind that instruction, whatever its own length came to by that (0.47 to 0.97 in the changed kernel). A plain copy, which took 0.29 at its shortest, ended 0.15 behind it in the same way (up to 1.09 in e4).
- It works the other way too: a 128x256 product of POOL took 0.73 before and 0.91 to 0.98 in batch 0 where a low part had begun first.
- After 4.14 us in which TensorE stood, the granted clock was 0.50 for the next stretch, and a rounded matmul cost 0.21 instead of 0.12. The clock fell as well behind the 3.24 of e2 and the 2.01 of e14; in e7, with pauses of 1.18 at most, it stayed at 1.00.
